# Gate and up tiles on new slot tables, and a fourth gate-up product on GpSimd

### What does this kernel compute?

```python
A = -jnp.exp(A_log)
xp = jnp.einsum('bld,rd->blr', x, x_proj_w)
dt_in, B, C = xp[..., :16], xp[..., 16:32], xp[..., 32:]
dt = jax.nn.softplus(jnp.einsum('blr,dr->bld', dt_in, dt_proj_w) + dt_proj_b)
dA = jnp.exp(dt[..., None] * A)
dBx = dt[..., None] * B[:, :, None, :] * x[..., None]
# per step: h = dA_t * h + dBx_t ; y = einsum('bdn,bn->bd', h, C_t)
x = _layernorm(x + y + D * x)
g = dequant(x, gate_wq, gate_scale); u = dequant(x, up_wq, up_scale)
x = _layernorm(x + dequant(silu(g) * u, down_wq, down_scale))
```

### What does the change do?

Tiles of gate and up go to slots one by one, at most three to a slot, with up tiles of pairs 1 and 3 ahead of the gates; the last unit has a table of its own in which gates and ups alternate. Pair 0 becomes the fourth pair whose up tiles ScalarE copies and GpSimd multiplies. Down starts in slot 12. The projections of a later unit move from slots 10 and 13 to slots 0 and 2, and C comes from two transposes of the copied projection in place of eight fp32 products. `hf` gets a lane for each pair and lies in the memory of `stage`. The end of the unit before (down scaling, second layernorm) takes later slots.

```diff
-GU = {3: (("G", 0), ("G", 1)), 4: (("G", 2),), 5: (("G", 3),), 6: (("U", 0),), 7: (("U", 1),),
-      8: (("U", 2), ("U", 3)), 9: (("G", 4), ("G", 5)), 10: (("G", 6),), 11: (("U", 4),),
-      12: (("U", 5), ("U", 6))}
+TILES_AT = {2: (("U", 2), ("U", 3), ("U", 6)), 3: (("U", 7), ("G", 0), ("G", 1)), 4: (("G", 2), ("G", 3), ("G", 4)),
+            5: (("G", 5), ("G", 6), ("G", 7)), 6: (("G", 8), ("G", 9), ("G", 10)), 7: (("G", 11), ("G", 12), ("G", 13)),
+            8: (("U", 10), ("U", 11), ("U", 0)), 9: (("U", 1), ("U", 4), ("U", 5)), 10: (("U", 8), ("U", 9), ("U", 12)),
+            11: (("U", 13),)}
+
+LAST_TILES_AT = {3 + p: (("G", 2 * p), ("G", 2 * p + 1)) for p in range(PAIRS)}
+for p in range(PAIRS):
+    LAST_TILES_AT[4 + p] = LAST_TILES_AT.get(4 + p, ()) + (("U", 2 * p), ("U", 2 * p + 1))
-BY_POOL = (1, 3, 5)
+BY_POOL = (1, 3, 5, 0)
-DOWN_AT = {14: (0, 14), 15: (14, 29), 16: (29, 44), 17: (44, 56)}
+DOWN_AT = {12: (0, 8), 13: (8, 20), 14: (20, 33), 15: (33, 46), 16: (46, 56)}
-XP_AT.update({(q - 2, 10): q for q in range(3, NU)})
+XP_AT.update({(q - 2, 0): q for q in range(3, NU)})
-DT_AT.update({(q - 2, 13): q for q in range(2, NU)})
+DT_AT[0, 12] = 2
+DT_AT.update({(q - 2, 2): q for q in range(3, NU)})
-SOFTPLUS_AT.update({(q - 2, 15): q for q in range(2, NU)})
+SOFTPLUS_AT[1, 0] = 2
+SOFTPLUS_AT.update({(q - 2, 13): q for q in range(3, NU)})
+PLUS_AT = {1: 0, 2: 1}
+LN2_AT = {6: 0, 7: 1}
+RSTD2_AT = {7: 0, 8: 1}
+NORM2_AT = {8: 0, 9: 1}
+UP_ORDER = (1, 3, 5, 0, 2, 4, 6)
+ORDER = (1, 3, 0, 2, 5, 4, 6)
...
-        hf = sb("hf", [P, 4, 2, TU])
+        hf = stage[:].rearrange("p a b -> p (a b)").bitcast(fp32).rearrange("p (l i t) -> p l i t", l=PAIRS, i=2)
...
 # TensorE
-            def pair(kind, q, p):
-                ps = fill(kind, q, p)
+            def tile(kind, q, t):
+                p, i = t // 2, t % 2
+                ps = fill(kind, q, p) if i == 0 else F[bank(kind, q, p)]
...
-            def project_c(q, ps):
+            def c_to_tok(q, ps):
+                pe.wait_ge(xp_set, q + 1)
                 for c in range(UC):
-                    for k in range(KC):
-                        last = nc.tensor.matmul(ps[:, TU + c * NS:TU + (c + 1) * NS], x_chan[:, q % 2, k, c * P:(c + 1) * P],
-                                                xw[:, k, RK:RK + NS], start=(k == 0), stop=(k == KC - 1))
+                    last = nc.tensor.transpose(ps[:, TU + c * 2 * NS:TU + (c + 1) * 2 * NS], xp[0:2 * NS, c * P:(c + 1) * P],
+                                               ident[0:2 * NS, 0:2 * NS])
...
 # ScalarE, a slot
-            GATES_AT = {4: (0, 1), 5: (2,), 6: (3,), 10: (4, 5), 11: (6,)}
-            UPS_AT = {8: 1, 9: 3, 13: 5}
-            CAST_AT = {8: (0,), 9: (2,), 10: (1,), 12: (3,), 13: (4,), 14: (5, 6)}
+            GATES_AT = {4: (0, 1), 5: (2,), 6: (3,), 7: (5,), 8: (6,)}
+            GATES_FIRST_AT = {7: 4}
+            UPS_AT = {3: 1, 4: 3, 9: 5, 10: 0}
+            CAST_AT = {8: (1,), 9: (3,), 11: (0, 2), 12: (5, 4), 13: (6,)}
+            SILUS_AT = {6: 0, 10: 1}
...
+                    if (r, s - 1) in XP_AT:
+                        take_xp(XP_AT[r, s - 1], F[bank("xp", XP_AT[r, s - 1], 0)])
+                    if ffn and s == 1:
+                        norm1(r - 1)
+                    if (r, s - 1) in XP_AT:
+                        take_c(XP_AT[r, s - 1], F[bank("xp", XP_AT[r, s - 1], 0)])
+                    if ffn and s == 1:
+                        high_x(r - 1, 0)
+                        high_x(r - 1, 1)
+                    if ffn and scans and s in UPS_AT:
                         ups(r - 1, UPS_AT[s])
+                    if ffn and scans and s in GATES_FIRST_AT:
+                        gates(r - 1, GATES_FIRST_AT[s], ACT.Identity)
                     if j + 1 < NS * NU:
...
                         exps(j + 1)
+                    if ffn and scans and s in GATES_AT:
+                        for p in GATES_AT[s]:
+                            gates(r - 1, p, ACT.Identity)
...
 # GpSimd
-            LOW_AT = {9: (0,), 10: (2,), 11: (1,), 13: (3,), 14: (4,), 15: (5, 6)}
+            PRODUCT_AT = {7: 1, 8: 3, 10: 0, 11: 5}
+            LOW_AT = {8: (1,), 9: (3,), 12: (0, 2), 13: (5, 4), 14: (6,)}
...
 # VectorE, a slot
+            PAIR_AT = {10: 2, 11: 4, 12: 6}
...
-                    if ends and s in (0, 2):
-                        scaled(r - 2, s // 2)
...
                     if scans:
                         scan(j)
-                    if ffn and s == 2:
+                    if ffn and s == 15:
+                        scaled(r - 1, 0)
+                    if ends and s == 0:
+                        scaled(r - 2, 1)
+                    if ffn and s == 1:
                         low_x(r - 1, 0)
                         low_x(r - 1, 1)
...
+                    if ffn and scans and s in PAIR_AT:
+                        pair_h(r - 1, PAIR_AT[s])
+                    if r == NU and 4 <= s < 4 + PAIRS:
+                        pair_h(r - 1, s - 4)
+                    if ends and s in LN2_AT:
+                        ln2(r - 2, LN2_AT[s])
```

More of the change, by code:

```diff
@@ L26, with order_of, up_order_of, tiles_at @@
 AXX = mybir.AxisListType.X
-GU = {3: (("G", 0), ("G", 1)), 4: (("G", 2),), 5: (("G", 3),), 6: (("U", 0),), 7: (("U", 1),),
-      8: (("U", 2), ("U", 3)), 9: (("G", 4), ("G", 5)), 10: (("G", 6),), 11: (("U", 4),),
-      12: (("U", 5), ("U", 6))}
+TILES_AT = {2: (("U", 2), ("U", 3), ("U", 6)), 3: (("U", 7), ("G", 0), ("G", 1)), 4: (("G", 2), ("G", 3), ("G", 4)),
[5 more added lines that the diff above has]
+    LAST_TILES_AT[4 + p] = LAST_TILES_AT.get(4 + p, ()) + (("U", 2 * p), ("U", 2 * p + 1))
 FIRST_GATES = 4
-BY_POOL = (1, 3, 5)
-DOWN_AT = {14: (0, 14), 15: (14, 29), 16: (29, 44), 17: (44, 56)}
+BY_POOL = (1, 3, 5, 0)
+DOWN_AT = {12: (0, 8), 13: (8, 20), 14: (20, 33), 15: (33, 46), 16: (46, 56)}
 XP_AT = {(0, 1): 1, (0, 10): 2}
-XP_AT.update({(q - 2, 10): q for q in range(3, NU)})
+XP_AT.update({(q - 2, 0): q for q in range(3, NU)})
 DT_AT = {(0, 3): 1}
-DT_AT.update({(q - 2, 13): q for q in range(2, NU)})
+DT_AT[0, 12] = 2
+DT_AT.update({(q - 2, 2): q for q in range(3, NU)})
 SOFTPLUS_AT = {(0, 4): 1}
-SOFTPLUS_AT.update({(q - 2, 15): q for q in range(2, NU)})
-CAST_ORDER = (0, 2, 1, 3, 4, 5, 6)
+SOFTPLUS_AT[1, 0] = 2
[6 more added lines that the diff above has]
+ORDER = (1, 3, 0, 2, 5, 4, 6)
+def order_of(q):
+    return ORDER if q < NU - 1 else tuple(range(PAIRS))
+def up_order_of(q):
+    return UP_ORDER if q < NU - 1 else tuple(range(PAIRS))
+def tiles_at(r, s):
+    return (TILES_AT if r < NU else LAST_TILES_AT).get(s, ())
 def psum_uses():
@@ L55, in psum_uses @@
                 order += [("x2T", r - 1, 0), ("x2T", r - 1, 1)]
-            if ffn and s in GU:
-                order += [(kind, r - 1, p) for kind, p in GU[s]]
             if (r, s) in XP_AT:
@@ L61, in psum_uses @@
                 order += [("dt", DT_AT[r, s], 0), ("dt", DT_AT[r, s], 1)]
[L62 to L65, removed]
+            if ffn:
+                order += [(kind, r - 1, t // 2) for kind, t in tiles_at(r, s) if t % 2 == 0]
+            for c in range(UC):
+                if ffn and s in DOWN_AT and DOWN_AT[s][0] <= 2 * OT * c < DOWN_AT[s][1]:
+                    order += [("down", r - 1, c)]
     return order
@@ L197, in product_done, with ups_done @@
             mine = by_pool(q, p)
-            n = len([x for x in range(p + 1) if by_pool(q, x) == mine])
+            n = len([x for x in order_of(q)[:order_of(q).index(p) + 1] if by_pool(q, x) == mine])
             return (hq_set, len(BY_POOL) * q + n) if mine else (h_set, 2 * ((PAIRS - len(BY_POOL)) * q + n))
         def rounded(q, p):
-            return PAIRS * q + CAST_ORDER.index(p) + 1
-        def lane(q, p):
-            return (rounded(q, p) - 1) % 4
+            return PAIRS * q + order_of(q).index(p) + 1
+        def ups_done(q, p):
+            return PAIRS * q + up_order_of(q).index(p) + 1
         def up_read(q, p):
@@ L301, in _ @@
             for r, scans, ffn, ends, setup in rounds():
-                for s in range(NS if r <= NU else 5):
+                for s in range(NS if r <= NU else 13):
                     if scans and s % 2 == 0 and r * 8 + s // 2 + 4 < 8 * NU:
@@ L314, in _ @@
                         load_tok(r + 2)
[L315 to L318, removed]
+                    if ends and s in NORM2_AT:
+                        rows_of(r - 2, NORM2_AT[s])
             for i in range(4):
@@ L339, in h_to_tok @@
                 last.then_inc(H_done, 1)
-            def pair(kind, q, p):
-                ps = fill(kind, q, p)
-                if kind == "G" and p == 0:
+            def tile(kind, q, t):
+                p, i = t // 2, t % 2
+                ps = fill(kind, q, p) if i == 0 else F[bank(kind, q, p)]
+                if (kind, t) in (tiles_at(q + 1, 2)[:1] or tiles_at(q + 1, 3)[:1]):
                     pe.wait_ge(w_conv, 2 * KC)
@@ L346, in pair @@
```

(104 more changed lines are left out.)

### What did one profiled run look like?

One profiled execution on the slowest core, in us unless ns is written; L12 is line 12 of the kernel. 1 busy time (PEld: TensorE's weight loads), 2 busy tenths in 40 slices (PEclk: granted clock), 3 DMA queues, 4 the chain that ended last, 5 costly groups with the idle time before them and its releaser, 6 DMA issues. The chain is left out here.

```text
span 622.0 us, 10748 instructions
## 1 busy us (share of the span) xinstructions
PE 516.9 (83%) x3607; PEld 392.4 (63%) x3607; DVE 538.1 (87%) x616; ACT 451.6 (73%) x896; POOL 484.8 (78%) x430
## 2 busy tenths in 40 slices
PE   8646659998789969898789979898789869979895
PEld 6435548874568547775568647775568447855772
DVE  3889999989998899989998899989999799996322
ACT  4799866887688956887698956887698656891431
POOL 2787768868699978999699978999599978973142
PEclk8655758999999898999999898999999798999999
DMA  6978103010131002210131102110111101000000
GB/s 220 383 250 314 36 24 105 26 36 18 51 120 36 35 23 89 77 36 18 52 118 37 35 17 91 47 35 18 52 50 38 34 33 54 2 0 1 35 2 34
DMA packets 22920, 41.70 MB, mean 67 GB/s; under 512 B 3265, under 2 KB 7617, under 8 KB 22866
## 3 DMA queue, kind: packets, MB, share of 16 engines
q1 hardware_dynamic: 21776, 40.85, 19.3%
q10 hardware_dynamic: 1090, 0.17, 0.2%
HBM read 36.68 MB, written 4.33 MB: 66 GB/s over the span
## 5 line engine op out<-in xcount | busy, mean ns | idle before, releaser
L637 POOL TENSOR_TENSOR dBx<-u_chan,Bb 128x1024 f32<-128x1024 f32 x126 | 298.1, 2366 | 6.2 <-DMA Bb<-B_rows 4.0
L737 DVE TENSOR_TENSOR_SCAN h<-psE,dBx 128x1024 f32<-128x1024 f32 x128 | 291.4, 2281 | 8.6 <-issue 6.8
L461 ACT ACTIVATE psE<-dt_chan,A 128x255 f32<-128x255 f32 x512 | 212.8, 466 | 39.5 <-DVE h L737 39.2
L338 PE MATMUL psH<-ident,h 128*128 128x128 f32 x1024 | 158.0, 297 | 78.4 <-DVE acc L751 59.5
L338 PEld LDWEIGHTS psH<-ident,h 128*128 128x128 f32 x1024 | 126.1, 153 | 107.1 <-DVE h L737 53.8
L751 DVE SCALAR_TENSOR_TENSOR acc<-psH,C_tok,acc 128x512 f32<-128x512 f32 x240 | 167.2, 738 | 15.2 <-PE psH L338 15.1
L402 PE MATMUL psF<-wd,hp 128*128 128x512 f16 x448 | 108.1, 396 | 0.0
L351 PE MATMUL psF<-xh,wg 128*128 128x256 f16 x448 | 103.0, 278 | 2.2 <-DVE xl L770 1.6
L351 PE MATMUL psF<-xl,wg 128*128 128x256 f16 x448 | 102.6, 277 | 0.0
L351 PE MATMUL psF<-xh,wu 128*128 128x256 f16 x448 | 99.9, 273 | 1.0 <-DVE hf L784 1.0
L351 PE MATMUL psF<-xl,wu 128*128 128x256 f16 x448 | 99.9, 273 | 0.0
(11 more groups left out here) (96 smaller groups left out, 473.6 us busy)
## 6 DMA issues: line engine op xcount, KB each, us to landing
Bb<-B_rows SPq DMA_DIRECT2D x63, 256.0 KB, 3.1
x_chan<-in_x_chan SPq DMA_DIRECT2D x8, 512.0 KB, 3.9
x_tok<-in_x SPq DMA_DIRECT2D x8, 512.0 KB, 4.4
out_y<-yb SPq DMA_DIRECT2D x16, 256.0 KB, 2.0
stage<-in_wg SPq DMA_DIRECT2D x2, 896.0 KB, 9.8
stage<-in_wu SPq DMA_DIRECT2D x2, 896.0 KB, 9.0
hp<-in_wg SPq DMA_DIRECT2D x2, 896.0 KB, 8.8
hp<-in_wu SPq DMA_DIRECT2D x2, 896.0 KB, 8.8
```

Of the source, the lines that this page charges most:

```text
L338: last = nc.tensor.transpose(H[c][:, k * P:(k + 1) * P], h[:, j % 4, k, c * P:(c + 1) * P], ident[:])
L461: nc.scalar.activation(E[:, j % 2, k, 1:TU], dt_chan[:, q % 3, k, 1:TU], ACT.Exp, scale=A[:, k, n:n + 1]).then_inc(dA_ready, 1)
L637: nc.gpsimd.tensor_tensor(dBx[:, j % 4], u_chan[:, q % 2], Bb[:, j // 2 % 4, j % 2:j % 2 + 1, :].to_broadcast([P, KC, TU]), ALU.mult).then ...
L737: nc.vector.tensor_tensor_scan(h[:, j % 4].rearrange("p k t -> p (k t)"), E[:, j % 2].rearrange("p k t -> p (k t)"), dBx[:, j % 4].rearran ...
```

### What were the times without the change?

| | |
|---|---|
| profiled execution | 623.82 us, span 622.0 us |
| VectorE busy | 538.1 us (87%) |
| TensorE busy, matmuls | 516.9 us (83%) |
| GpSimd busy | 484.8 us (78%) |
| ScalarE busy | 451.6 us (73%) |
| scan on VectorE | 128 of 2.28 us |
| accumulation on VectorE | 240 of 0.74 us |
| product on VectorE (`pair_h`) | 70 of 0.47 us, two to a pair |
| product on GpSimd (`product`) | 21 of 1.28 us |
| VectorE waiting for down | 21.1 us, longest 5.2 us |
| VectorE waiting for a gate or up tile | 19.2 us, longest 8.7 us |
| VectorE waiting for the transposes | 15.1 us, longest 1.9 us |

### Did it help?

New time over old: 1.0515, so slower.

The kernel after takes 660.56 us (median of 4 runs, 659.65 to 663.11) beside 628.96 us before: 1.0515 times as long, 95% interval 1.0474 to 1.0556. The forecast was 607 us.

What follows compares the result with a forecast made beforehand. VectorE was taken to set the pace in seven middle rounds: about 4.75 us saved less 1.7 leaves 3 us a round, 21 in seven, plus one in the tail; 629 - 22 = 607 us, range 595 to 621.

Steps and rivals of the forecast that it cites:

- VectorE sets the pace, and what it waits for is the loss: Seven middle rounds: VectorE, busy 64.95 us of 70, paces them and stands still for little more than its two large waits.
- Both large waits go, and with one product less VectorE saves 4.75 us a round: VectorE's rounds: waits of 1.93 us (scan's transposes) and 2.05 us (down) vanish, one product of 0.85 us goes; about 4.75 us.
- GpSimd has about 63 us of work in 68, which fits: GpSimd in a middle round: busy 61.60 us of 70, it gets 1.28 us more in a shorter round, about 63 of 68.
- Slot 2 with the dt products overruns; 1.7 us a round for this and for GpSimd: TensorE's slot with the dt projection overruns, VectorE hiding only a scan's length; with GpSimd's extra work, 1.7 us a round back.
- The rival for slower: ScalarE's decays, late behind norm and silu, 638 us: Round's start and later: queued decays and late tiles cost 6 us a round, giving 638 us; slower by over 1%: chance 0.06.
- The tail gains a microsecond: After the middle rounds: gate, up and down matmuls stay; less of the previous round's down is left, saving one more microsecond.

### Why was the prediction wrong?

The prediction expected 607 us, 22 us less than the 629 us of before; the kernel took 660.6 us. The sign was wrong.

**The main cause** is GpSimd's order at the end of a round. Down was moved two slots forward, and TensorE needs the last low part (what the fp16 rounding leaves over of a product) in slot 14. GpSimd still made each slot's dBx, the scan's input (2.4 us), first, and had a fourth product (1.3 us) in slot 10 besides. In round 2 the last low part started 7.4 us after its rounded value was there; TensorE stood still for low parts 25.6 us in all, with the transposes for VectorE behind it. With the low parts of the last slots put ahead of dBx, and nothing else changed, the kernel took 638.9 us and TensorE's waits for low parts were 12.1 us; with pair 0's product also back on VectorE, and its two copies off ScalarE, it took 632.8 us with 2.8 us of such waits. That is 21.7, and then 27.8, of the 31.6 us lost.

**Step by step:**

- *VectorE sets the pace, and what it waits for is the loss.* The second half held: its busy time fell from 538 to 534 us, and its waits for the transposes rose from 15.1 to 50.2 us. The first did not outlast the change: the chain that ended last goes 38% through TensorE, 27% through ScalarE, 15% through GpSimd and 6% through VectorE.
- *Both large waits go, and with one product less VectorE saves 4.75 us a round.* This step failed. The waits moved and grew. The one of 1.93 us behind the projections became one of 4.6 to 5.0 us in slot 2, in four of the five rounds that have them (3.0 us in the other). The one of 2.05 us for down became three, 1.43, 1.68 and 2.89 us in round 2. Starting down earlier did not make it end earlier for VectorE, because its last inputs were not made earlier: the last low part was done 66.9 us into round 2 (224.80 - 157.88), and 66.3 us into such a round before (357.84 - 291.57). The size was too large as well: 1.93 + 2.05 = 3.98 us was read in one round, among the longest, and counted seven times. Over the seven rounds of the kernel before, VectorE waited 9.4 us behind the projections, which only five rounds have, and 11.1 us for down: 20.5 us, 2.9 us a round.
- *GpSimd has about 63 us of work in 68, which fits.* This is where the sum missed the cause. The total did fit: it was busy 493 of 661 us. But a sum over a round does not tell when one result in it comes. In round 2, from 213.6 to 224.8 us, it ran without a pause worth the name, and the low part that TensorE waited for was the last in that line.
- *Slot 2 with the dt products overruns; 1.7 us a round for this and for GpSimd.* The mechanism was right, the size wrong: in round 2 VectorE waited 4.59 us at the start and 6.0 us at the end. I took tiles at 0.88 us, which is the length at full clock. There TensorE was granted 0.50 (1.2 GHz): the dt products took 3.78 us, and 10.2 us passed between two sets of transposes. Cutting the dt products to one column gave 8.3 us once the low parts went first (638.9 to 630.6 us), and 5.3 us while they did not.
- *The rival for slower: ScalarE's decays, late behind norm and silu, 638 us.* It had the sign, not the cause: VectorE's scans waited 4.0 us for the decays in the whole kernel after, and 16.9 us for anything. ScalarE as such is not cleared: no run took work off it alone, and the chain that ended last goes through its decays for 10% of the span.
- *The tail gains a microsecond.* It lost about three in the profiled executions: from the start of the last scan to the end it took 63.8 us after (661.1 - 597.35) and 60.9 before (622.0 - 561.15).

**Why nothing was won with both costs, at the end and at the start of a round, cut down.** With the low parts first and the dt products cut, the kernel took 630.6 us, as long as before. VectorE's wait for down is then gone from all seven rounds, but for transposes it waits 9.9 us in slot 2 and 14.1 us behind down, where TensorE still waits 12.0 us for low parts. These 24.0 us replace 23.5 us before, for transposes and down in the same rounds. The product taken off VectorE saves some 0.8 us a round, and GpSimd, which feeds every scan, gets 1.3 us for it. Put alone into the old tables, the fourth product made the kernel 0.5% slower (632.2 us): the scan in about slot 8 then waited 1.5 to 1.7 us in every round for its dBx.

How much of slot 2's loss is the half clock can be estimated from rows at both levels. At full clock eight dt products took 2.26 us (two times 1.13, in slot 13 of the kernel before), the 24 matmuls of three tiles 2.62 us (254.22 to 256.84 us after) and the transposes 0.87 us: 5.75 us in place of the 10.2 measured. By this estimate 4.4 us, about the whole wait of 4.59 us, is the clock. The run with the low parts first bears part of it out: of rounds 2 to 5, the three whose transposes ahead of dt still had a clock of 1.00 waited 3.5 us in slot 2, and the one that had 0.50 waited 4.74 us.

What stays open: no run ran slot 2 wholly at full clock, or had the dt products in another slot. Low parts first, pair 0 on VectorE and dt cut were not run all together, so it is not known whether the rest of the change then gains anything.

### What carries over to other kernels?

When a consumer is moved forward in fixed slot tables, follow its last input back through the order of the engine that makes it: an engine at 75% can still deliver one result 7 us late, and another order in three slots of a round gave back 21.7 us here. An engine that waits in order also holds back everything behind the wait, so work that others need at once (here the transposes) should not stand behind work whose inputs come late. And cost a slot by the clock of that stretch, not by the clock of the busy middle.

### What did the runs show of the hardware?

TensorE's granted clock fell to half at the start of a round, after a stretch with little for it to do (1.68 us busy from 161 to 165 us), and was half (0.50, 1.2 GHz) from 165 to 174.5 us. The same dt matmuls show it, in the list of their durations (min/median/max in ns), before and after:

```profile
L374 PE MATMUL psF<-dtin,dtw_sb x56: 374/374/629, 30.3 to 419.6; 17*128 17x256 f32 x56
```

```profile
L396 PE MATMUL psF<-dtin,dtw_sb x56: 374/629/791, 28.3 to 401.0; 17*128 17x256 f32 x56
```

Before, they stood mostly in slot 13, behind tiles, with a median of 374 ns; with most of them in slot 2, behind a wait, it is 629 ns. The Trainium skill ("TensorE: Matmul & The Clock Gate", Part 1) says that the throttled clock is the default state and that activity releases it. The trace agrees: 0.50 from 165 to 174.5 us, in which matmuls ran nearly without a gap, and 1.00 from 178 to 194 us. At the end of the round, after TensorE had stood still 1.57 and 2.66 us, it was 0.64 from 225 to 228.5 us.
